# A decoder layer's scan inputs: another softplus polynomial, a convolution that reads PSUM, and two jobs on GpSimd

**Trace summary.** The page is one execution under the profiler, slowest core; times in us unless marked ns, Lnnn a source line. Parts: engine busy times, 40 slices in busy tenths (PEclk is TensorE's granted clock), DMA queues, the critical chain, the costliest instruction groups (busy, mean ns, idle before and its releaser), DMA issues.

```text
span 1601.9 us, 23120 instructions
## 1 busy us (share of the span) xinstructions
PE 1392.0 (87%) x7536; PEld 1135.9 (71%) x7536; DVE 1295.8 (81%) x2377; ACT 1046.5 (65%) x2411; POOL 1137.5 (71%) x613
## 2 busy tenths in 40 slices
PE   5547699989899989899989899985579898998996
PEld 2114688878788978788878788874457676776784
DVE  5998688898888989899989898897558587586575
ACT  4887466666666657667657666764458567577474
POOL 1346489887889988899878799988586266266263
PEclk8768899999999999999999999998799999999998
DMA  6584555666856675765766765665442122212121
GB/s 210 174 288 159 179 140 142 172 172 152 213 145 141 167 193 150 207 163 127 184 171 176 183 164 140 145 187 105 120 137 80 33 93 73 70 51 66 34 67 60
DMA packets 130312, 225.50 MB, mean 141 GB/s; under 512 B 11704, under 2 KB 61376, under 8 KB 128656
## 3 DMA queue, kind: packets, MB, share of 16 engines
q1 hardware_dynamic: 120400, 188.36, 36.7%
q0 software_dynamic: 9792, 35.66, 14.3%
HBM read 145.99 MB, written 77.99 MB: 140 GB/s over the span
## 4 chain that ended last, share of the span: by engine, by line
PE 38%; DVE 24%; issue 12%; POOL 11%; ACT 8%; DMA 6%; SPq 1%; POOLq 0%; DVEq 0%; ACTq 0%
PE banks L598 10%; PE banks L600 9%; PE banks L599 9%; POOL act_buf L1969 6%; DMA x_lo<-scratch_xs 3%; DVE negmax L1111 3%; PE banks L1515 2%; DVE state L1171 2%; PE banks L1517 2%; PE banks L1516 2%; DVE prob L1125 2%; DVE qT_lo L1101 1%; DVE banks L412 1%; DVE banks L441 1%; ACT banks L935 1%
## 5 line engine op out<-in xcount | busy, mean ns | idle before, releaser
L1304 POOL TENSOR_TENSOR state<-state,Cn 128x1024 f32<-128x1024 f32 x100 | 244.7, 2447 | 73.0 <-DVE state L1171 72.4
L1969 POOL TENSOR_TENSOR act_buf<-act_buf,wb 128x512 f32<-128x512 f32 x128 | 165.6, 1295 | 171.8 <-ACT act_buf L1875 170.0
L1279 POOL TENSOR_TENSOR state<-dtu_sb,Bn 128x1024 f32<-128x1024 f32 x103 | 249.2, 2420 | 27.2 <-DMA Bn<-scratch_bc 25.4
L1171 DVE TENSOR_TENSOR_SCAN state<-banks,state 128x512 f32<-128x512 f32 x206 | 250.4, 1216 | 2.6 <-ACT banks L989 2.0
L989 ACT ACTIVATE banks<-dt_sb,negA 128x512 f32<-128x512 f32 x256 | 177.5, 693 | 91.2 <-DVE state L1171 72.8
L598 PE MATMUL banks<-x_hi,w_hi 128*128 128x512 f32 (+1 forms) x512 | 189.5, 370 | 47.2 <-DMA x_lo<-scratch_xs 14.0
L600 PE MATMUL banks<-x_hi,w_lo 128*128 128x512 f32 (+1 forms) x512 | 180.1, 352 | 0.0
L599 PE MATMUL banks<-x_lo,w_hi 128*128 128x512 f32 (+1 forms) x512 | 179.8, 351 | 0.0
L598 PEld LDWEIGHTS banks<-x_hi,w_hi 128*128 128x128 f32 x512 | 102.9, 201 | 68.5 <-issue 28.7
L2044 DVE TENSOR_TENSOR banks<-banks,act_buf 128x512 f32<-128x512 f32 x136 | 94.4, 694 | 48.4 <-PE banks L1517 24.6
L2034 DVE TENSOR_TENSOR hid_lo<-banks,hid_hi 128x512 fp32r<-128x512 f32 x136 | 93.7, 689 | 46.3 <-ACT hid_hi L1887 44.4
(11 more groups left out here) (226 smaller groups left out, 4590.1 us busy)
## 6 DMA issues: line engine op xcount, KB each, us to landing
scratch_y<-state POOLq DMA_DIRECT2D x52, 512.0 KB, 5.8
x_hi<-scratch_xs SPq DMA_DIRECT2D x32, 512.0 KB, 6.1
x_lo<-scratch_xs SPq DMA_DIRECT2D x32, 512.0 KB, 9.1
Cn<-scratch_bc SPq DMA_DIRECT2D x64, 256.0 KB, 3.7
Bn<-scratch_bc SPq DMA_DIRECT2D x64, 256.0 KB, 4.0
scratch_acc<-acc_sb SPq DMA_DIRECT2D x64, 256.0 KB, 2.1
wb<-scratch_wT SPq DMA_DIRECT2D x64, 256.0 KB, 3.2
acc_sb<-scratch_acc SPq DMA_DIRECT2D x48, 256.0 KB, 3.0
```

The source lines that it names most:

```text
L1171: nc.vector.tensor_tensor_scan(row, dA[:, :], row, 0.0, ALU.mult, ALU.add) \
L1279: nc.gpsimd.tensor_tensor(ring(k), dtu[:, 2 * h:2 * h + 2, :], Bn[:, state % NB, :].unsqueeze(1).broadcast_to([P, 2, T]), ALU.mult).then_i ...
L1304: nc.gpsimd.tensor_tensor(to, ring(k), Cn[:, state % NB, :].unsqueeze(1).broadcast_to([P, 2, T]), ALU.mult).then_inc(S["gated"], 1)
L1969: nc.gpsimd.tensor_tensor(act_[:, N % 3, :], act_[:, N % 3, :], wb[:, E % 3, :], ALU.mult) \
```

**Timings so far.**

| | before |
|---|---|
| median of 3 runs | 1608.31 us (1606.69 to 1609.02) |
| profiled execution, its own time | 1604.03 us |
| its span in the profile | 1601.9 us |
| PE busy | 1392.0 us (87%) |
| DVE busy | 1295.8 us (81%) |
| ACT busy | 1046.5 us (65%) |
| POOL busy | 1137.5 us (71%) |
| chain that ended last | PE 38%, DVE 24%, issue 12%, POOL 11%, ACT 8%, DMA 6% |

**Task.**

```python
x = einsum("bld,ed->bel", hidden_states, in_proj_w)
xc = conv_general_dilated(x, conv_w, padding=[(3, 0)], feature_group_count=512)   # 4 taps, causal
x = silu(xc + conv_b)                                # u
dt_low, Bm, Cm = split(einsum("bdl,ed->bel", x, x_proj_w), [16, 32], axis=1)
dt = softplus(einsum("brl,dr->bdl", dt_low, dt_proj_w) + dt_proj_b)
...
state = state * exp(dt * A) + (dt * u) * B           # the scan
y = einsum("bdn,bn->bd", state, C) + D * u
```

**Patch.** Softplus: the series of five coefficients becomes z times a product of two quadratics in z squared. ScalarE makes both factors with Square (one operation more a half than before), and VectorE needs three operations a half in place of five. Convolution: the first tap reads PSUM and writes an SBUF tile y, and each further tap reads the PSUM columns shifted and adds into y from column 1, 2 or 3 on; the copy and the zeros are gone, and PSUM stays as projected, so the next batch is projected as soon as the taps of this one are done. GpSimd makes x's upper halves in all batches, and D times u for batches 0 to 2 (batch 3's stays on ScalarE). The waits follow.

```diff
@@ -46,8 +46,8 @@
 TOPK = 8
 ROUTE_SCALE = 2.5
 
-ATANH = (2.0000000078777487, 0.6666631593508026, 0.40024853723499904,
-         0.27961418834331303, 0.2817465726538725)
+QUAD_A = (0.5307980526093445, -0.4093556631981305, 0.5640685191562652)
+QUAD_B = (1.2674236980356128, 1.1272198434599028)
 
 
 WGT = 0
...
@@ -140,7 +141,7 @@
     xhi = sb("x_split_hi", [P, KT * T], F32R)
     xlo = sb("x_split_lo", [P, KT * T], F32R)
     th = sb("tanh", [P, CT, T])
-    xpad = sb("xpad", [P, CT, TAPS - 1 + T])
+    y = sb("conv", [P, CT, TAPS - 1 + T])
     ctxT = sb("ctxT", [P, 2, 2, T])
     win = sb("win", [P, 2, CT * P])
     wxp = sb("wxp", [P, CT, RANK + 2 * NS])
...
@@ -158,9 +159,9 @@
 
     psV = banks[:, 0:4, :]
     psX = banks[:, 4:8, :]
-    psD = psX[0:RANK + 2 * NS, 1, :]
+    psD = psX[0:RANK + 2 * NS, 3, :]
     names = ("in_loaded", "cols_loaded", "weights_loaded", "ctx_loaded0", "ctx_loaded1", "raw_loaded",
-             "pad_zero", "inproj_done", "pad_done", "conv_step", "tanh_done", "u_done", "xdbl_ps",
+             "inproj_done", "conv_step", "tanh_done", "u_done", "xdbl_ps",
              "xdbl_sb", "dt_ps", "v_done", "act_step", "guess_done", "recip_done", "z_done",
              "square_done", "poly_step", "dt_done", "dtu_done", "dtu_last", "x_hi", "x_lo", "ud_done",
              "bc_stored", "xs_stored", "y_stored", "dt_stored0", "dt_stored1", "dtu_stored0", "dtu_stored1")
...
@@ -214,7 +215,7 @@
             if p > 0:
                 sp.wait_ge(S["dt_done"], 2 * p - 1)
                 store("dt", p - 1, 0, dt, "dt_stored0")
-                sp.wait_ge(S["ud_done"], CT * p)
+                sp.wait_ge(S["ud_done"], 2 * p if p < B else 2 * (B - 1) + CT)
                 for h in range(2):
                     store("y", p - 1, h, ud, "y_stored")
                 sp.wait_ge(S["dtu_done"], 2 * p - 1)
...
@@ -239,8 +240,8 @@
             if c == 0:
                 pe.wait_ge(S[f"ctx_loaded{b % 2}"], 16 * (b // 2 + 1))
             if b > 0:
-                pe.wait_ge(S["u_done"], 2 * (b - 1) + c // 2 + 1)
-                if c == 1:
+                pe.wait_ge(S["conv_step"], 16 * (b - 1) + 8 * (c // 2) + 7 + c % 2)
+                if c == 3:
                     pe.wait_ge(S["xdbl_sb"], b)
             for k in range(2):
                 mm = nc.tensor.matmul(psX[:, c, :], win[:, k, c * P:(c + 1) * P], ctxT[:, b % 2, k, :],
...
@@ -257,19 +258,19 @@
                              start=True, stop=True).then_inc(S["dt_ps"], 1)
 
         pe.wait_ge(S["in_loaded"], 16)
+        for c in range(CT):
+            project(0, c)
         for p in range(B + 1):
-            project(p, 0)
             if p == B:
                 ahead["project"](pe, S, range(0, 1))
             dt_project(p - 1, 0)
             dt_project(p - 1, 1)
             if p == B:
                 ahead["project"](pe, S, range(1, 2))
-            project(p, 1)
-            project(p, 2)
-            project(p, 3)
             dt_project(p - 1, 2)
             dt_project(p - 1, 3)
+            for c in range(3):
+                project(p + 1, c)
             if p < B:
                 if p == 0:
                     pe.wait_ge(S["weights_loaded"], 32)
...
@@ -277,14 +278,10 @@
                     pe.wait_ge(S["u_done"], 2 * p + c // 2 + 1)
                     mm = nc.tensor.matmul(psD, wxp[:, c, :], u[:, p % 2, c, :], start=c == 0, stop=c == CT - 1)
                 mm.then_inc(S["xdbl_ps"], 1)
+            project(p + 1, 3)
 
     def scalar(act):
         step = chained(act, S["act_step"])
-
-        def pad(b, c):
-            if b < B:
-                act.wait_ge(S["inproj_done"], CT * b + c + 1)
-                nc.scalar.copy(xpad[:, c, TAPS - 1:], psX[:, c, :]).then_inc(S["pad_done"], 1)
 
         def magnitude(b, h):
 
...
@@ -309,7 +306,9 @@
             if b >= 0:
                 act.wait_ge(S["z_done"], 2 * b + h + 1)
                 step(nc.scalar.activation(half(z2, h), half(z, h), ACT.Square))
-                nc.scalar.activation(half(psV, h), half(z2, h), ACT.Copy, scale=ATANH[4]) \
+                step(nc.scalar.activation(half(psV, h), half(z2, h), ACT.Square,
+                                          scale=QUAD_A[0], bias=s["two"][:, 1:2]))
+                nc.scalar.activation(half(z2, h), half(z2, h), ACT.Square, bias=s["two"][:, 2:3]) \
                     .then_inc(S["square_done"], 1)
 
         first["scalar"](act, S, step)
...
@@ -321,14 +320,10 @@
                 if p > 1:
                     act.wait_ge(S["bc_stored"], 16 * (p - 1))
                 nc.scalar.copy(xdbl[:, :], psD).then_inc(S["xdbl_sb"], 1)
-            pad(p, 0)
             magnitude(p - 1, 0)
-            pad(p, 1)
             guess(p - 1, 0)
             if p == B:
                 ahead["scalar"](act, S, (), range(0, 1))
-            pad(p, 2)
-            pad(p, 3)
             magnitude(p - 1, 1)
             guess(p - 1, 1)
             if p < 3:
...
@@ -337,16 +332,9 @@
                 square(p - 1, 0)
                 ahead["scalar"](act, S, (), range(1, 3))
             if p < B:
-                act.wait_ge(S["raw_loaded"], 16 * (p + 1))
-                if p > 0:
-                    act.wait_ge(S["xs_stored"], 32 * p)
-                for n in range(2):
-                    cut = slice(n * CH, (n + 1) * CH)
-                    nc.scalar.copy(xhi[:, cut], xraw[:, cut]).then_inc(S["x_hi"], 1)
-            if p < B:
                 for c in range(CT):
                     act.wait_ge(S["conv_step"], 16 * p + 8 * (c // 2) + 7 + c % 2)
-                    nc.scalar.activation(th[:, c, :], psX[:, c, :], ACT.Tanh).then_inc(S["tanh_done"], 1)
+                    nc.scalar.activation(th[:, c, :], y[:, c, 0:T], ACT.Tanh).then_inc(S["tanh_done"], 1)
 
                 nc.scalar.preload_act_table_set("natural_log_exp_and_others")
             if p < B:
...
@@ -356,9 +344,8 @@
                 ahead["scalar"](act, S, range(2, 4), ())
             elif p == B:
                 ahead["scalar"](act, S, (), range(3, 5))
-            if p > 0:
-                if p > 1:
-                    act.wait_ge(S["y_stored"], 32 * (p - 1))
+            if p == B:
+                act.wait_ge(S["y_stored"], 32 * (p - 1))
                 for c in range(CT):
                     nc.scalar.activation(ud[:, c, :], u[:, (p - 1) % 2, c, :], ACT.Copy,
                                          scale=s["Dcol"][:, c:c + 1]).then_inc(S["ud_done"], 1)
...
@@ -370,6 +357,14 @@
                 nc.gpsimd.tensor_tensor(half(z, h), half(z2, h), half(e, h), ALU.mult) \
                     .then_inc(S["z_done"], 1)
 
+        def skip(b):
+            if b > 0:
+                pool.wait_ge(S["y_stored"], 32 * b)
+            for h in range(2):
+                nc.gpsimd.tensor_tensor(half(ud, h), half(u[:, b % 2], h),
+                                        s["Dcol"][:, 2 * h:2 * h + 2].unsqueeze(2).broadcast_to([P, 2, T]),
+                                        ALU.mult).then_inc(S["ud_done"], 1)
+
         def drive(b, h):
             pool.wait_ge(S["dt_done"], 2 * b + h + 1)
             if b > 0:
...
@@ -377,11 +372,16 @@
             nc.gpsimd.tensor_tensor(half(dtu, h), half(dt, h), half(u[:, b % 2], h), ALU.mult) \
                 .then_inc(S["dtu_done"], 1)
 
-        nc.gpsimd.memset(xpad[:, :, 0:TAPS - 1], 0.0).then_inc(S["pad_zero"], 1)
         for p in range(B + 1):
             scaled(p - 1, 0)
             scaled(p - 1, 1)
             if p < B:
+                pool.wait_ge(S["raw_loaded"], 16 * (p + 1))
+                if p > 0:
+                    pool.wait_ge(S["xs_stored"], 32 * p)
+                for n in range(2):
+                    cut = slice(n * CH, (n + 1) * CH)
+                    nc.gpsimd.tensor_copy(xhi[:, cut], xraw[:, cut]).then_inc(S["x_hi"], 1)
                 for n in range(2):
                     cut = slice(n * CH, (n + 1) * CH)
                     pool.wait_ge(S["x_hi"], 2 * p + n + 1)
...
@@ -393,6 +393,7 @@
                 drive(p - 1, 0)
                 if p < B:
                     drive(p - 1, 1)
+                    skip(p - 1)
 
     def vector(dve):
         step = chained(dve, S["poly_step"])
...
@@ -401,17 +402,19 @@
             if b >= B:
                 return
             for n in range(2 * TAPS):
-                j, c = n // 2, 2 * h + n % 2
-                if j == 0:
-                    dve.wait_ge(S["pad_done"], CT * b + c + 1)
-                    ins = nc.vector.tensor_scalar(psX[:, c, :], xpad[:, c, 0:T], cols[:, c, 0:1],
-                                                  cols[:, c, TAPS:TAPS + 1], ALU.mult, ALU.add)
+                back, c = n // 2, 2 * h + n % 2
+                tap = cols[:, c, TAPS - 1 - back:TAPS - back]
+                if back == 0:
+                    if b > 0:
+                        dve.wait_ge(S["u_done"], 2 * (b - 1) + h + 1)
+                    dve.wait_ge(S["inproj_done"], CT * b + c + 1)
```

(32 more changed lines are left out.)

**Forecast.** VectorE was taken to pace the input preparation until about 160 us. The terms -19.7 + 5.5 - 3 + 1 = -16.2 us took 1608.3 to about 1592 us, range 1583 to 1602.

**After the run.** Change in run time: -0.34%.

| | before | after |
|---|---|---|
| median | 1605.89 us (1601.55 to 1611.38, 12 runs) | 1601.91 us (1594.17 to 1605.17, 12 runs) |
| ratio to before | | 0.9966, 95% interval 0.9952 to 0.9979 |
| span of the profiled execution | 1601.9 us | 1598.5 us |
| softplus of the last batch ends | 159.87 us | 153.31 us |
| 13th scan of VectorE begins | 218.71 us | 3.7 us earlier |

The medians lie 4.0 us apart. The ratio, whose interval leaves out 1, says 0.34%, which is 5.5 us of 1605.89; gains in time are given by the ratio from here on. That is about a third of the 16.2 us that were forecast. The first line of the page after the change, to be set beside the table of before: VectorE lost 12 us of work and ScalarE 14.3, GpSimd gained 25.7.

A forecast was written before the change was run, and what follows sets the result against it.

The forecast's parts named there:

- the first and largest term: Softplus: two of five VectorE operations leave each of eight halves, 16 x 1.231 = 19.7 us off the pacing engine.
- The 4 to 6 us that ScalarE had free: Stretches from 60 to 120 us: ScalarE has 4 to 6 of 30 us free, while VectorE is nearly full.
- charged as a small delay of softplus (5.5 us in all): After each batch's tanh VectorE waits for the added Square: about 1 us in four batches, 1.5 more in the last.
- 2 us (3 less 1): Projection made a batch ahead removes 3 us of VectorE's wait for the padded copy; GpSimd's later products cost 1 us.
- Its later products delay the stores and the next weight load; I charge 1 us.: GpSimd's added casts and products fit the stage, but its later products delay stores and weight load: 1 us lost.
- gave back 1.5 us for the last: Last batch: nothing else fills VectorE while it waits for the squares, so 1.5 us more is lost.
- the 3 us that were counted: Convolution head: early projection removes most of VectorE's 8.4 us wait; 3 us counted, as the start awaits its first load.
- The strongest way to the other side: GpSimd late: product before squares 5 us late in four batches, weight load 5 us; about 1612 us; slower 0.07.
- the 2.36 charged: GpSimd's two added casts and two products a batch cost 2.36 us each, at most 9.4 us a batch.

The follow-up runs named there:

- both edits: Kernel after with the tanh written to PSUM and the load of weight tiles 6 and 7 issued ahead of stage 1's stores; ratio to before 0.9939 (0.9916 to 0.9961).

**Why the prediction was right in direction and far too large.**

The forecast was 1592 us, 16.2 us below before, range 1583 to 1602. The change measured 1601.91 us against 1605.89: 4.0 us by the medians, 5.5 us by the ratio (0.9966, interval 0.9952 to 0.9979), less than half of the forecast either way. That the time lies inside the range at all, by 0.1 us, is luck: the forecast started from 1608.31 us, the median of three runs, and 0.9966 of that is 1602.8.

**The main cause.** The step that failed is the ground of the first and largest term: "16 x 1.231 = 19.7 us leave the pacing engine", as if VectorE alone paced every stage. The operations did leave VectorE: the series took 39.4 us there and takes 19.6. But a shorter stage then ran into waits that VectorE does not set. The largest is a load of weights that ScalarE needs ahead of the tanh: softplus of batch 0 ended 5.8 us sooner, the weights landed at 85.1 us (83.0 before), and the tanh behind them began at 87.1 us, against 86.8. With that load alone issued ahead of the stores the kernel took 0.9923 (0.9900 to 0.9946), which by the ratios is 6.9 of the 10.7 us that were missing.

The second wait is ScalarE's own. With the polynomial alone, on the kernel before, the time was 1.0014 of before (0.9999 to 1.0029): of the 14.2 us that this term had been given net of the Squares, none came. VectorE was full, 29.6 of 30 us, and ScalarE, busy 23.6 to 25.8 of 30, was the next in line. It runs in order, its copy of the small projection x_dbl heads the following batch, and the new Squares and D times u stand ahead of that copy, which came 2.6 us later (99.34 against 96.75 us). VectorE, done sooner, waited 17.5 us for ScalarE's padded copies, where it had waited 8.4. The 4 to 6 us that ScalarE had free were no room for more work there. The Square had been charged as a small delay of softplus (5.5 us in all) and not as a delay of the next batch; in the full change VectorE waits 1.1 us in all for the Squares, and 14.8 us for ScalarE's guess of the reciprocal, where it waited 4.2.

**The moves belong to the same gain.** With the moves alone (convolution out of PSUM, upper halves and D times u on GpSimd) the kernel took 1.0020 (1.0004 to 1.0036), where the forecast had them bring 2 us (3 less 1). With D times u put back on ScalarE in the full change it took 1.0000 (0.9986 to 1.0015). So neither part is worth anything alone, and both together give 0.9966: one frees VectorE and loads ScalarE, the other frees ScalarE. Laid on top of the moves, the polynomial did bring most of its term: the last softplus ended at 153.3 us, against 165.8 with the moves alone, and the ratio fell from 1.0020 to 0.9966. The prediction had the parts as separate terms to be added, and they don't add.

**"Its later products delay the stores and the next weight load; I charge 1 us."** Right mechanism, wrong size. After softplus of batch 0 the chain ran through GpSimd's products and five stores to the weight load. With the moves alone it landed at 88.1 us and the tanh began 3.2 us later than before; in the full change it landed at 85.1 us, and all of the 5.8 us of lead was gone. Issued ahead of those stores, it brought the 13th scan instruction behind the phase 6.8 us forward in the trace. This is the largest single piece of the missing gain that a run gave back. It isn't only the later issue: with the polynomial alone the load was issued 4.7 us sooner than before and landed at the same time, 83.1 us, presumably behind the transfers already queued. The early load was not run on the kernel before, so how much of its gain that kernel would have had as well is open.

**A cost that was not in the sum.** The convolution now leaves its result in SBUF, so VectorE's product u reads both operands there, and while GpSimd works it takes 2.1 us on average and up to 3.4, where it took 1.2; its eight operations rose from 9.4 to 16.4 us. The pairs of products u in three batches took 1.7, 3.2 and 2.2 us longer this way. The prediction put this at nothing. With the tanh written to PSUM, and GpSimd's work as it was, all eight fell back to 1.21 us, the last softplus ended 2.6 us and the 13th scan began 4.2 us earlier in the trace, although the squares now had to wait for u; the timed ratio, 0.9962 (0.9949 to 0.9976), doesn't resolve it. So the slow u is shown, and what it cost in time is not. The Trainium skill ("SBUF — State Buffer", "Who interferes with whom") says that a VectorE instruction with two SBUF inputs contends with a GpSimd instruction that reads SBUF, and that with at most one, outside VectorE's 2-port modes, it does not. By that rule the traces agree, 2052 ns median against 1212. The weight tiles' lower halves, with both operands in SBUF, show the same in the kernel before: 3.43 us for two beside a GpSimd product, against 0.69 us for one alone.

**The last two stages.** The prediction gave back 1.5 us for the last. In fact VectorE, without a convolution to fill it, waited 4.9 and 4.1 us there for ScalarE's guess of the reciprocal (1.1 and 3.1 before): from u of batch 3 to the first use of the guess lay 12.2 us of TensorE and ScalarE, 1.0 us of it a wait for a store, and the shorter softplus beside it does not shorten them. Behind that, 6.6 us of lead at the end of softplus became 3.7 us at the 13th scan. The chain there runs through GpSimd's own last product, which ended at 158.6 us (157.9 before): it waited 2.1 us for rows whose load stood behind the stores of D times u, and took 3.4 us beside a VectorE product, where it took 2.4. No run changed this order, so what it cost is not shown.

**What held.** The wait at the head of the convolution, 8.4 us for the padded copy, is now 1.6 us for TensorE, a fall by more than the 3 us that were counted, and the chain reached GpSimd's work only where stores or loads hung on it. The strongest way to the other side, products late by 5 us a batch on GpSimd, did not come: ScalarE waited 0.4 us in all for the product before the squares, GpSimd's casts and D times u took 1.4 and 1.9 us, less than the 2.36 charged, and with D times u taken off it the kernel was no faster. (Its two costs, 5 us in four batches and 5 us for the load, add up to 25 us and would have ended near 1617 us and not at 1612.) An earlier scan does move the end, roughly: the traces of the change, of the early load and of both edits have leads of 3.7, 10.5 and 11.9 us at the 13th scan, and the timed gains were 5.5, 12.4 and 9.8 us.

**What to carry to other kernels.**

Before work is shifted from a full engine, look at the second engine of the same loop: if it is busy some 80% and hands a result to the next round, the added work can stand in its queue ahead of that result, and the gain of either change alone may be nothing. Time each part alone and both together, since two parts that each bring nothing can bring something as a pair. And when a stage gets shorter, list the loads whose issue stands behind that stage's stores in the same queue; they may be the next wall. Moving one issue brought about as much here as the change itself.

**What the runs showed of the hardware.**

A three-operand VectorE instruction over 128x1024 with one operand in PSUM (the product u) took 1.21 us beside the same work of GpSimd, and with both in SBUF 1.22 to 3.37 us. GpSimd's cast over 128x1024 took 1.04 us at its fastest and its product with a broadcast column 1.89 us, against 2.35 us for a product of two full tiles. A 256 KB load behind a busy queue landed 13 to 14 us after its issue at 70 us, and 8 and 9 us after its issue at 75 and 76 us: in all cases near 83 to 85 us.
